# Attention maxima in pairs of 64-row matmuls with one reduction per pair, and the gate-value product on GpSimd, in a cross-attention and feed-forward block

**Trace summary.** One profiled execution on the slowest core, in us unless ns is written; L12 is line 12 of the kernel. 1 busy time (PEld: TensorE's weight loads), 2 busy tenths in 40 slices (PEclk: granted clock), 3 DMA queues, 4 the chain that ended last, 5 costly groups with the idle time before them and its releaser, 6 DMA issues.

```text
span 467.1 us, 11765 instructions
## 1 busy us (share of the span) xinstructions
PE 428.8 (92%) x4620; PEld 345.4 (74%) x4620; DVE 336.9 (72%) x689; ACT 314.7 (67%) x578; POOL 238.1 (51%) x226
## 2 busy tenths in 40 slices
PE   6867979979999799999999799999999999889997
PEld 6745757757887678877887678877887878547973
DVE  4776577957797778967797778967797578465542
ACT  6848875877479555887479555887479745875541
POOL 5678952797029810696029810696029910692000
PEclk9978889989999999999999999999999999989999
DMA  8798669263702542035501542035502251000001
GB/s 286 281 254 307 227 188 285 71 193 101 185 3 54 151 108 55 1 88 148 131 4 44 162 104 60 1 89 148 130 3 48 69 131 31 3 24 24 2 25 46
DMA packets 21239, 49.79 MB, mean 107 GB/s; under 512 B 4672, under 2 KB 5184, under 8 KB 21184
## 3 DMA queue, kind: packets, MB, share of 16 engines
q1 hardware_dynamic: 20862, 48.24, 36.1%
q10 hardware_dynamic: 322, 0.80, 0.7%
HBM read 23.86 MB, written 4.19 MB: 60 GB/s over the span
## 4 chain that ended last, share of the span: by engine, by line
PE 53%; DVE 16%; POOL 16%; ACT 6%; issue 5%; DMA 2%; ACTq 1%; POOLq 0%; SPq 0%; DVEq 0%
PE bank L640 18%; POOL plo L1264 10%; PE bank L660 7%; PE bank L441 5%; PE bank L518 5%; PE bank L442 5%; PE bank L443 5%; DVE mneg L1060 4%; PE bank L551 3%; DVE xn L1110 2%; POOL xr L1272 2%; DVE osum L1073 2%; PE bank L476 2%; ACT phi L836 1%; PE bank L569 1%
## 5 line engine op out<-in xcount | busy, mean ns | idle before, releaser
L1264 POOL TENSOR_TENSOR plo<-p,phi 128x512 f16<-128x512 f32 x128 | 153.5, 1219 | 52.3 <-ACT phi L836 51.9
L640 PE MATMUL bank<-x2T,wgate 128*128 128x128 fp8e4 x2048 | 130.3, 221 | 0.8 <-ACT x2T L848 0.7
L640 PEld LDWEIGHTS bank<-x2T,wgate 128*128 128x128 fp8e4 x2048 | 117.1, 99 | 14.2 <-issue 5.3
L1060 DVE TENSOR_REDUCE mneg<-bank 128x4 fp32r<-128x512 f32 x128 | 85.1, 686 | 21.5 <-PE bank L518 21.1
L833 ACT ACTIVATE p<-bank 128x512 f32<-128x512 f32 x128 | 77.6, 606 | 25.1 <-PE bank L551 22.4
L836 ACT ACTIVATE phi<-bank 128x512 f16<-128x512 f32 x128 | 77.4, 605 | 0.0
L660 PE MATMUL bank<-wlin,act 128*128 128x512 fp8e4 x256 | 73.8, 384 | 0.0
L859 ACT CAST ff<-bank 128x512 bf16<-128x512 f32 x64 | 37.5, 586 | 53.1 <-PE bank L640 53.0
L551 PE MATMUL bank<-qs,ks 98*128 98x512 f32 x128 | 56.1, 438 | 6.6 <-ACT phi L836 2.8
L569 PEld LDWEIGHTS bank<-vt,plo 128*128 128x128 f16 x512 | 32.0, 97 | 37.9 <-issue 21.1
L855 ACT ACTIVATE gate<-bank 128x512 bf16<-128x512 f32 x64 | 38.2, 597 | 32.2 <-PE bank L640 31.1
(11 more groups left out here) (113 smaller groups left out, 826.8 us busy)
## 6 DMA issues: line engine op xcount, KB each, us to landing
qs<-cq SPq DMA_DIRECT2D x90, 128.0 KB, 2.5
stage<-in_w SPq DMA_DIRECT2D x14, 512.0 KB, 5.1
ks<-khl SPq DMA_DIRECT2D x96, 64.0 KB, 2.0
cin<-in_ctx SPq DMA_DIRECT2D x8, 512.0 KB, 4.2
xr<-in_x SPq DMA_DIRECT2D x16, 256.0 KB, 4.4
out<-xr SPq DMA_DIRECT2D x16, 256.0 KB, 2.5
xr<-in_w SPq DMA_DIRECT2D x6, 512.0 KB, 5.8
raw_g<-in_w SPq DMA_DIRECT2D x4, 512.0 KB, 6.1
```

Source lines behind the costliest of these rows:

```text
L640: mm = pe.matmul(out[:, h * SEQ:(h + 1) * SEQ], wgate8[:, UH * v + h, kk, part, :], x2T[:, b % NB, kk, :], start=kk == 0, stop=kk == KT - 1)
L1060: dve.tensor_reduce(dst[:, :, 2 * half:2 * half + 2, j].rearrange("p a r -> p r a"), bank_of("S", q, i, s)[:, :].rearrange("p (r a k) -> p ...
L1264: pool.tensor_tensor(plo[:, e % PBUF, :], p32[:, e % P32BUF, :], phi[:, e % PBUF, :], ALU.subtract).then_inc(plo_ok, 1)
```

**Starting point.**

| what | value |
|---|---|
| median of 2 runs | 477.06 us (474.98 to 479.14) |
| the profiled execution | 469.11 us, span 467.1 us |
| TensorE matmul busy | 428.8 us (92%) |
| VectorE busy | 336.9 us (72%) |
| ScalarE busy | 314.7 us (67%) |
| GpSimd busy | 238.1 us (51%) |
| shares of the chain that ended last | TensorE 53%, VectorE 16%, GpSimd 16%, ScalarE 6% |

**Reference program.**

```python
x = x + xattn(layernorm(x), ctx)     # softmax(q k^T / 4) v, 32 heads of 16, 8 key groups, float32
x = x + ffn(layernorm(x))            # fp8 operands:
#   gate = gelu(x8 @ w_gating[0]); ff = x8 @ w_gating[1]      hidden 2048
#   out  = fp8(gate * ff) @ w_linear
```

**Change tried.** Two matmuls, each contracting 64 rows, fill the two banks of a pair; one semaphore increment and one reduction serve both. A0 and A1 are now one pair, as are T0 and T1. Each period has 8 groups in place of 16 single scores. The first group goes into the T pair, and all the others into the A pair, one after another. The even batch's `turn_out` waits for the reduction of the first group. `product` moves from VectorE to GpSimd in the first seven periods, and GpSimd's `context_lo` stands between products.

```diff
-S_EARLY = {True: {16: 1, 17: 1, 18: 2}, False: {15: 1, 16: 1, 17: 1, 18: 2}}
-M_EARLY = {True: {17: 1, 18: 1}, False: {16: 1, 17: 1, 18: 1}}
-EARLY_BANK = {True: ("T0", "T1"), False: ("G1", "T0", "T1")}
+S_EARLY = {17: 1, 18: 1}
+M_EARLY = {18: 1}
+S_UNITS = {4: (2, 2, 1, 1), 8: (1, 1, 1, 1, 1, 1, 0, 0), 12: (0,) * 12}
...
+                    seq += pair(("S", q, i, g), "T" if early_group(q, i, g) else "A")
...
-                pe.matmul(bank_of("S", q, i, s)[:, :], cq[:, 0, j, tok(i)], kmask[:, 2 * half:2 * half + 2, :, tok(i)],
-                          start=True, stop=True).then_inc(s_done, 1)
+                if early_group(q, i, j):
+                    pe.wait_ge(phi_ok, TILES * q)
+                else:
+                    for side in range(2):
+                        take_bank("S", q, i, j, side)
+                for side in range(2):
+                    rows = slice(64 * side, 64 * side + 64)
+                    mm = pe.matmul(bank_of("S", q, i, j, side)[:, :], cq[rows, 0, j, tok(i)],
+                                   kmask[rows, 2 * side:2 * side + 2, :, tok(i)], start=True, stop=True)
+                mm.then_inc(s_done, 1)
...
# turn_out, even batch
-                        pe.wait_ge(max_ok, early_done(p + 1, "T0"))
+                        pe.wait_ge(max_ok, early_done(p + 1))
...
# TensorE, the units: after up(p, k, 0) and, for k == 1, project_out
-                    for s in range(per * k, per * k + per):
-                        if s % per == per // 2:
-                            up(p, k, 1)
-                        if s >= early:
-                            scores(q, *divmod(s, SBANKS))
+                    for g in range(early, early + S_UNITS[ups][k]):
+                        scores(q, *divmod(g, SGROUPS))
+                    early += S_UNITS[ups][k]
+                    up(p, k, 1)
...
# VectorE
-                dve.tensor_reduce(dst[:, :, 2 * half:2 * half + 2, j].rearrange("p a r -> p r a"),
-                                  bank_of("S", q, i, s)[:, :].rearrange("p (r a k) -> p r a k", r=2, a=2),
+                dve.tensor_reduce(dst[:, :, :, j].rearrange("p a r -> p r a"),
+                                  group_banks(q, i, j)[:, :, :].rearrange("p h (r a k) -> p (h r) a k", r=2, a=2),
                                   AX_X, ALU.max, negate=True).then_inc(max_ok, 1)
...
# VectorE, the units (before residual(c_b) at k == 1)
-                    for s in range(per * k, per * k + per):
-                        if s % per == per // 2 and k:
-                            product(u0 + k - 1)
-                            act_fp8(u0 + k - 1)
-                        if s >= early:
-                            maxima(q, *divmod(s, SBANKS))
-                    if not per and k:
-                        product(u0 + k - 1)
+                    for g in range(early, early + S_UNITS[ups][k]):
+                        maxima(q, *divmod(g, SGROUPS))
+                    early += S_UNITS[ups][k]
+                    if k:
+                        if not on_pool:
+                            product(u0 + k - 1)
                         act_fp8(u0 + k - 1)
...
# GpSimd, after the 16 tiles of a period
+            def product(u):
+                pool.wait_ge(gelu_ok, u + 1)
+                pool.wait_ge(ff_ok, u + 1)
+                if u >= 2:
+                    pool.wait_ge(act_ok, u - 1)
+                pool.tensor_tensor(prod[:, u % 2, :], gate[:, u % 2, :], ff[:, u % 2, :], ALU.mult).then_inc(prod_ok, 1)
...
-                if p:
-                    norm2_rstd(NB * p)
+                for k in range(ups):
+                    if q < NP and k:
+                        product(u0 + k - 1)
+                    if p and k == 1:
+                        norm2_rstd(NB * p)
+                    if q + 1 < NP and k == ups - 1:
+                        context_lo(q + 1, 0)
+                if q < NP:
+                    product(u0 + ups - 1)
                 if q + 1 < NP:
-                    for h in range(2):
-                        context_lo(q + 1, h)
+                    context_lo(q + 1, 1)
```

More of the change, by code:

```diff
@@ L45 @@
 SROWS = 96
-SBANKS = 2 * HPG
+SGROUPS = HPG
+NSG = NB * SGROUPS
 UH = 4
@@ L100, in chain_in_e, with early_group, pair @@
     return b == 0 or (b % NB == 1 and b < BATCHES - 1)
-def early_bank(q, i, s):
-    names = EARLY_BANK[q == 1]
-    return names[s] if q and i == 0 and s < len(names) else None
+def early_group(q, i, g):
+    return q > 0 and i == 0 and g == 0
 def bank_sequence():
+    def pair(key, name):
+        return [(key + (side,), f"{name}{side}") for side in range(2)]
     seq = [(("X", 0, 0), "G0"), (("X", 0, 1), "G1"), (("K", 0), "A0"), (("V", 0), "A1"),
            (("Q", 0, 0), "T0"), (("Q", 0, 1), "T1")]
-    seq += [(("S", 0, 0, s), name) for s, name in enumerate(("O0", "O1", "A0", "A1", "G0", "G1", "O0", "O1"))]
+    for g, name in enumerate("OAGO"):
+        seq += pair(("S", 0, 0, g), name)
     seq += [(("M", 0, 0), "T0")]
-    seq += [(("S", 0, 1, s), name) for s, name in enumerate(("A0", "A1", "G0", "G1", "A0", "A1", "G0", "G1"))]
-    keys = []
+    for g, name in enumerate("AGAG"):
+        seq += pair(("S", 0, 1, g), name)
     for p in range(NP):
@@ L118, in bank_sequence @@
         if q < NP:
-            keys += [("K", q), ("V", q)]
-        keys += [("M", p, 1)]
+            seq += [(("K", q), "A0"), (("V", q), "A1")]
+        seq += [(("M", p, 1), "A0")]
         if q < NP:
-            keys += [("X", q, 0), ("X", q, 1), ("Q", q, 0), ("Q", q, 1)]
-            keys += [("S", q, i, s) for i in range(NB) for s in range(SBANKS) if not early_bank(q, i, s)]
-    seq += [(key, f"A{n % 2}") for n, key in enumerate(keys)]
+            seq += [(("X", q, 0), "A1"), (("X", q, 1), "A0"), (("Q", q, 0), "A1"), (("Q", q, 1), "A0")]
+            for i in range(NB):
+                for g in range(SGROUPS):
+                    seq += pair(("S", q, i, g), "T" if early_group(q, i, g) else "A")
     at, last, in_front = {}, {}, {}
@@ L199, in xattn_ffn_kernel @@
         rstd2 = sb("rstd2", [P, NB], F32)
-        bank = [ctx.enter_context(nc.psum_tensor(f"bank{i}", [P, D], F32)) for i in range(8)]
-        A, T, O, G = bank[0:2], bank[2:4], bank[4:6], bank[6:8]
+        pairs = {name: ctx.enter_context(nc.psum_tensor(f"banks_{name}", [P, 2, D], F32)) for name in "ATOG"}
+        A, T, O, G = ([pairs[name][:, n, :] for n in range(2)] for name in "ATOG")
         bank_named = {f"{name}{n}": pair[n] for name, pair in (("A", A), ("T", T), ("O", O), ("G", G)) for n in range(2)}
@@ L282, in bank_free, with group_banks, early_done @@
             if kind == "S":
-                return max_ok, TILES * q + SBANKS * key[2] + key[3] + 1
+                return max_ok, NSG * q + SGROUPS * key[2] + key[3] + 1
             return mrow_ok, NB * q + key[2] + 1
         def bank_of(*key):
-            if key[0] == "S" and early_bank(*key[1:]):
-                return bank_named[early_bank(*key[1:])]
             return bank_named[BANK_AT[key]]
+        def group_banks(q, i, g):
+            return pairs[BANK_AT["S", q, i, g, 0][0]]
         def m_bank(q, i):
             return T[1] if q and i == 0 else bank_of("M", q, i)
-        def early_done(q, name):
-            return TILES * q + EARLY_BANK[q == 1].index(name) + 1
+        def early_done(q):
+            return NSG * q + 1
         def project_source(q, part):
@@ L339, in mask_k @@
                 sp.wait_ge(k_hi, 2 * (q + 1))
-                sp.wait_ge(s_done, TILES * q)
+                sp.wait_ge(s_done, NSG * q)
                 for hp in range(PAIRS):
@@ L503, in project_q, with scores @@
                     mm.then_inc(q_done, 1)
-            def scores(q, i, s):
-                j, half = divmod(s, 2)
-                if i == 0 and s == 0:
+            def scores(q, i, j):
+                if i == 0 and j == 0:
                     pe.wait_ge(*((k_masked, 16 * PAIRS * q) if q else (k_masked_first, 1)))
-                if i == 0 and s % SBANKS in (0, SBANKS // 2):
+                if i == 0 and j % 2 == 0:
                     pe.wait_ge(q_hi, 2 * q + j // 2 + 1)
[L511 to L515, removed]
-                else:
-                    take_bank("S", q, i, s)
-                pe.matmul(bank_of("S", q, i, s)[:, :], cq[:, 0, j, tok(i)], kmask[:, 2 * half:2 * half + 2, :, tok(i)],
-                          start=True, stop=True).then_inc(s_done, 1)
+                if early_group(q, i, j):
+                    pe.wait_ge(phi_ok, TILES * q)
+                else:
+                    for side in range(2):
[5 more added lines that the diff above has]
+                mm.then_inc(s_done, 1)
             def turn_max(q, i):
-                pe.wait_ge(max_ok, TILES * q + SBANKS * (i + 1))
+                pe.wait_ge(max_ok, NSG * q + SGROUPS * (i + 1))
                 if i or q == 0:
@@ L599, in project_out @@
                         if b // NB + 1 < NP:
```

(72 more changed lines are left out.)

**Forecast.** TensorE was taken to set the pace among the units. 2.9 us more per middle period, 17 us over six, less about 3 us at the start and first period: 477 + 14 = 491 us, 8 times in 10 between 475 and 501.

**Outcome.** New time over old: 1.1374, so slower.

| | before | changed |
|---|---|---|
| median | 471.59 us (465.36 to 479.14, 10 runs) | 543.87 us (530.7 to 555.25, 11 runs) |
| ratio | | 1.1374, 95% interval 1.1239 to 1.1508 |
| the profiled execution's span | 467.1 us | 546.7 us |
| mean granted TensorE clock | 0.974 | 0.891 |

The change makes the kernel 14% slower.

A forecast was written before the change was run, and what follows sets the result against it.

The forecast's parts named there:

- First failed term: Units of a middle period: 3.3 + 1.0 - 1.4 = 2.9 us more each, over six periods 17 us.
- 3.3 us by which the output projection would start late: Seam, middle period: projection starts behind two more half units, near 227.0 where it was 223.77 before.
- 1 us ahead of turn_x2: Behind the projection: the fourth group's reduction stands ahead of the residual, another 1 us before turn_x2.
- 1.4 us saved by the pairs: Units, middle period: six pairs replace 11 scores; with matmuls side by side TensorE saves 5 x 0.28 = 1.4 us.
- turn_out was put some 2 us late: Seam from attention to units: turn_out waits for a whole pair's reduction, starting at 221.9 where it was 219.85.
- Second failed term: Among the units: the product leaves VectorE, which does not set the pace there; that alone buys almost nothing.
- Third failed term: Start and first period, where reductions stand in line: they give back about 3 us.
- The two 64-row matmuls of a pair do run side by side: TensorE, each pair: side by side expected, saving 1.4 us per period; one after the other would add 0.3 us.
- The two reductions in one saved little: VectorE: merging two reductions saves little, since two back to back took 1.28 us already.
- The rival, 471 us: Seam already waits for VectorE; fewer operations bring reduction and output chain early, saved scores show: 471 us; no own chance given.

**Why the prediction was wrong.**

It forecast 491 us (475 to 501), 14 us above the 477 us measured until then; the kernel took 543.87 us against 471.59 us, a ratio of 1.1374. The direction and the place were right, and three terms of the sum were wrong.

**The main cause: the order at the seam between attention and units.** turn_out, the first step of the even batch's output chain, shares its banks with the first group of scores and now waits for a reduction over a whole pair; the third group of scores stands in the first unit and waits until the single A pair is free again. In a profiled period TensorE waited 2.2 us and 0.9 us at these places, and 1.2 and 0.8 us more at turn_x2. With nothing changed but two schedule tables (the first reduction one slot earlier, the third group behind the output projection) the ratio fell from 1.1374 (1.1239 to 1.1508) to 1.0836 (1.0736 to 1.0935), and a period's units from 33.0 to 26.7 us, against 24.1 us before. With the product back on VectorE and the pairs as in the change, 1.1192 (1.1082 to 1.1302) remained, so GpSimd is not the main cause.

**First failed term: a middle period's units, put at 2.9 us more.** They took 8.9 us more in the profiles. The 2.9 us were 3.3 us by which the output projection would start late, 1 us ahead of turn_x2, and 1.4 us saved by the pairs. The two waits at the seam came as forecast: turn_out was put some 2 us late, and TensorE waited 2.19 us for it. But the granted clock stood in no term: the work behind the waits was priced at the durations of units that run at 1.00. Behind turn_out it was 0.50 for 8 us, and half a unit took 1.7 us, not 0.91. The projection had started 4.46 us after the last early score's matmul (219.31 to 223.77) and now started 10.49 us after it (249.01 to 259.50): 6.0 us late. With idle matmuls in TensorE's waits, which left the causes of the waits as they were, the clock stayed at 1.00, the projection was 3.7 us late, close to the 3.3 us, and the units fell to 29.6 us. So in the profiles 3.4 of the 8.9 us are the clock, and the other 5.5 us are there at full clock. For whole runs (1.1225, 1.1124 to 1.1327, with the idle matmuls) this share is less certain.

The rest of this term's miss is two smaller sizes. The waits at turn_x2 were 1.2 and 0.8 us, twice the 1 us, with a clock of 0.67 for 5 us behind them. And the pairs saved next to nothing: two single scores with two half units had taken 2.39 us (236.79 to 239.18), and a pair with two half units takes 2.31 us at full clock (263.23 to 265.54). Two half units without a score take 1.77 us, so eleven singles cost 11 x 0.31 us and six pairs 6 x 0.54 us, and a period saves 0.2 us, not 1.4 us. At full clock that gives 3.7 + 2.0 - 0.2 = 5.5 us.

**Second failed term: GpSimd's part, put at "almost nothing".** That looked only at what VectorE is rid of. On the kernel before, the product on GpSimd alone cost 24.7 us by the medians (491.2 against 466.49 us) and 16.6 us in the shortest of four runs. Most of it is in attention: 215.6 us in place of 196.0 us in the profiles. The last products and context_lo queue up on GpSimd at the end of the units. TensorE waits up to 1.9 us for context_lo, and VectorE's fp8 write beside them took up to 1.48 us in place of 0.43 us. The statistics of the next norm, behind the last fp8 write on VectorE, start 2.8 us after the exp table load in place of 1.5 us, and GpSimd's first rstd 4.6 us after it in place of 3.8 us. Moving context_lo ahead removed TensorE's wait but not the late statistics, and saved nothing in all (493.34 us, ratio 1.06, 1.0498 to 1.0703): norm2_apply then took 5.84 us in four periods beside GpSimd operations in a row. Which of these makes how much of the loss stays open: the holds of norm2_apply also differ between periods of one run (1.38 or 4.74 us in the kernel before).

**Third failed term: the start and the first period, put at 3 us less.** No row stood behind it. In the profiles the start came 0.9 us earlier (first GELU table load at 60.62 us, before at 61.57 us), but the first period's units took 24.8 us in place of 19.5 us.

**What was right.** The two 64-row matmuls of a pair do run side by side: both together were listed with 0.49 us, where a single score was listed with 0.47 us. The Trainium skill, "TensorEngine Tiling (Array Packing)", section "Theoretical Speedup", gives up to 2 times for a dimension of at most 64. Here the next matmul started 0.42 us after the pair (263.23 to 263.65), against 0.32 us after a single score, and the matmuls ahead of a pair took 0.1 us longer, so that little of this was left in the stream of units. The two reductions in one saved little, as forecast: 1.22 us against 1.28 us for two.

**The rival, 471 us,** had assumed that VectorE, with less to do, would come early at the seam. Its busy time fell from 336.9 to 321.4 us, but what the seam waits for is one operation's place in VectorE's order, and that moved back: turn_out could start behind the second single reduction before, and now starts 0.1 us after a whole pair's reduction has ended (251.61).

**What to carry to other kernels.**

When single buffers are merged into a pair, two buffers in turn become one: look at who waited for the first half alone, and at what now stands in program order behind the wait for the whole. Price new TensorE waits with the clock too; here work behind a wait of 2.2 us ran at half the clock for 8 us, and idle matmuls in the wait are a quick way to see how much of a loss that is. Price a saving in the stream in which it stands: the pairs, side by side as they ran, saved 0.2 us of a period. Work moved to an engine that looks idle is not free when that engine's next stage is its busy one: check what queues up at the change of stage, and what it holds up on the engine it shares with.

**What the runs showed of the hardware.**

- The granted clock averaged 0.69 over the 5.0 us behind a wait of TensorE of 2.19 us, where TensorE had been busy for 0.88 us of the 3.07 us up to the wait's end. In another period of the same run, with the same wait and 0.87 us busy in 3.06 us, it stayed at 1.00. Neither the length of the wait nor the busy time told these two apart; why stays open.
- VectorE's norm2_apply, which reads and writes only SBUF, takes 0.55 us alone. It took 1.38, 4.73 or 5.84 us when it started 0.07 us behind a GpSimd operation, and ended 0.28 us after the first, the fourth or the fifth of GpSimd's operations in a row. The Trainium skill, "SBUF — State Buffer", section "SBUF: two separate sides", says that a GpSimd operation and a VectorE operation that uses the port pair they share (one in a two-port mode, or with two inputs from SBUF) lock that pair: whichever starts first holds it for its whole instruction, and the other blocks. The blocking agrees with the trace; whether norm2_apply ran in such a mode, no run here shows. The trace goes further: up to four more GpSimd operations went ahead of the waiting VectorE one, and what decides their number stays open.
- A pair of 64-row matmuls into two banks was listed with 0.49 us for both together, where one 128-row matmul of the same columns was listed with 0.47 us. In a stream of half units the pair cost 0.54 us of TensorE's time and the single one 0.31 us.
